# Cross-attention scores in sixteen 32x32 TensorE tiles instead of row quarters, with every engine's order laid out anew

### Which function is being tuned?

```python
def _L0_xattn_ref(q, k, v, mask, ...):          # NH = 16, HD = 8
    Q = split_heads(q @ w_q.T + b_q)
    K = split_heads(k @ w_k.T + b_k)
    V = split_heads(v @ w_v.T + b_v)
    scores = jnp.einsum('bhqd,bhkd->bhqk', Q, K) / np.sqrt(HD)
    scores = jnp.where(mask == 0, -1e9, scores)
    weights = jax.nn.softmax(scores, axis=-1)
    out = jnp.einsum('bhqk,bhkd->bhqd', weights, V)
    ...
    return out @ w_o.T + b_o
```

### Which lines change?

In `scores`, the shifts and the float32 products are cut into 32 columns of weights each, so that all three kinds of product run in 32x32 tiles. A stage then has 16 shift products in place of 4, and 16 float32 products in place of 4; the columns streamed through each of them stay 512. The semaphore `scored` is raised for all four banks in the last turn of the loop (`c == U - 1`). `peaks` stays as it was. `ORDER` is written anew for TensorE, VectorE, ScalarE and GpSimd: nearly the same stages in another sequence, with other banks.

```diff
                 pe.wait_ge(n_placed[j], 32)
-                for i, out in enumerate(outs):
-                    pair = slice(i * RG, i * RG + 2)
-                    pe.matmul(out[:], lift[pair, :], shift_rows[pair, j % ROOMS, :], start=False, stop=False,
-                              tile_position=(i * RG, 0))
-                for i, out in enumerate(outs):
-                    at = slice(i * RG, (i + 1) * RG)
-                    pe.matmul(out[:].rearrange("p (h q) -> p h q", h=HPG), kT[at, j * P:(j + 1) * P],
-                              q_own[at, g % 2, :, b * L:(b + 1) * L], start=False, stop=True,
-                              tile_position=(i * RG, 0)).then_inc(scored, 1)
+                for c in range(U):
+                    for i, out in enumerate(outs):
+                        pair, to = slice(i * RG, i * RG + 2), slice(c * RG, (c + 1) * RG)
+                        pe.matmul(out[to, :], lift[pair, to], shift_rows[pair, j % ROOMS, :], start=False, stop=False,
+                                  tile_position=(i * RG, c * RG))
+                for c in range(U):
+                    for i, out in enumerate(outs):
+                        at, to = slice(i * RG, (i + 1) * RG), slice(c * RG, (c + 1) * RG)
+                        last = pe.matmul(out[to, :].rearrange("p (h q) -> p h q", h=HPG),
+                                         kT[at, j * P + c * RG:j * P + (c + 1) * RG],
+                                         q_own[at, g % 2, :, b * L:(b + 1) * L], start=False, stop=True,
+                                         tile_position=(i * RG, c * RG))
+                        if c == U - 1:
+                            last.then_inc(scored, 1)
```

A part of TensorE's order, from the first `scores` on:

```diff
-        values.3@0 finals.3@6 queries.2@5 scores.00@3417 peaks.20@0625 turn_shifts.1@3 weigh.00@4 turn1.3@1
-        peaks.21@7062 scores.01@3514 turn_raw.00@7 kv_rows.0@0 queries.3@6 scores.10@3251 peaks.30@7460
-        turn_shifts.2@3 weigh.01@2 peaks.31@5137 weigh.10@4 scores.11@2605 turn_raw.01@1 turn_raw.10@4
-        turn_on.00@3 kv_rows.1@7 scores.20@2631 scores.21@0547 turn_on.01@2 turn_shifts.3@6 weigh.11@3
-        weigh.20@1 project.0@2 turn_on.10@6 turn_raw.11@0 turn_raw.20@5 scores.30@3126 scores.31@4705
...
+        values.3@5 queries.2@4 finals.3@1 scores.00@3275 peaks.20@0416 turn_shifts.1@3 weigh.00@2 turn1.3@7
+        peaks.21@0541 scores.01@2673 kv_rows.0@0 queries.3@5 turn_raw.00@4 scores.10@2167 peaks.30@0543
+        weigh.01@2 peaks.31@1607 turn_shifts.2@5 weigh.10@4 scores.11@5321 turn_on.00@6 turn_raw.01@4
+        turn_raw.10@0 kv_rows.1@5 scores.20@7634 scores.21@2105 turn_shifts.3@7 turn_on.01@6 turn_on.10@3
+        weigh.11@7 weigh.20@6 project.0@4 turn_raw.11@2 kv_sums.0@3 scores.30@7614 turn_raw.20@3 weigh.21@0
+        scores.31@5726 turn_on.11@0 turn_raw.21@1 weigh.30@4 project.1@5 turn2.0@0 turn_on.20@3 turn_on.21@7
```

More of the change, by code:

```diff
@@ L65 @@
         taps_sum@0 taps_spectrum@1 spectra.0@2 spectra.1@3 turn0.0@4 turn0.1@5 inverse.0@6 gates.0@7 gates.1@0
[L66 to L69, removed]
@@ L75 @@
[L75 to L79, removed]
@@ L80 @@
[L80 to L89, removed]
+        inverse.1@1 mixes.0@2 keys.0@4 mixes.1@5 finals.0@3 rank_product@7 keys.1@6 finals.1@0 turn0.2@1
@@ new lines @@
+        spectra.2@2 gates.2@5 any_rows@3 turn1.0@4 pen_turn@1 pen_move@0 queries.0@2 spectra.3@6 inverse.2@3
+        peaks.00@4170 peaks.01@2536 mixes.2@4 turn0.3@1 inverse.3@7 turn1.1@0 gates.3@4 finals.2@1 queries.1@2
+        mixes.3@0 peaks.10@5437 peaks.11@1206 turn_shifts.0@5 values.0@4 turn1.2@5 values.1@3 values.2@7
+        values.3@5 queries.2@4 finals.3@1 scores.00@3275 peaks.20@0416 turn_shifts.1@3 weigh.00@2 turn1.3@7
+        peaks.21@0541 scores.01@2673 kv_rows.0@0 queries.3@5 turn_raw.00@4 scores.10@2167 peaks.30@0543
@@ new lines @@
+        weigh.01@2 peaks.31@1607 turn_shifts.2@5 weigh.10@4 scores.11@5321 turn_on.00@6 turn_raw.01@4
+        turn_raw.10@0 kv_rows.1@5 scores.20@7634 scores.21@2105 turn_shifts.3@7 turn_on.01@6 turn_on.10@3
+        weigh.11@7 weigh.20@6 project.0@4 turn_raw.11@2 kv_sums.0@3 scores.30@7614 turn_raw.20@3 weigh.21@0
+        scores.31@5726 turn_on.11@0 turn_raw.21@1 weigh.30@4 project.1@5 turn2.0@0 turn_on.20@3 turn_on.21@7
+        turn_raw.30@1 weigh.31@2 project.2@4 turn_on.30@5 turn_raw.31@6 ffn_hidden.0@3701 turn_on.31@2
@@ new lines @@
+        turn_weight.0@4 turn2.1@6 project.3@3 ffn_hidden.1@7526 lows.0@0 lows.1@1 ffn_out.0@7 turn2.2@3
+        ffn_out.1@5 turn2.3@2 ffn_hidden.2@6017 ffn_hidden.3@3524 turn3.0@6 lows.2@0 turn3.1@1 kv_sums.1@7
+        ffn_out.2@3 features.0@6 features.1@0 lows.3@1 energies.0@5 energies.1@2 ffn_out.3@3 feature_rows.0@4
+        feature_rows.1@6 turn_e.0@0 kv_rows.2@7 turn3.2@1 self_out.0@5 turn_e.1@3 turn_weight.1@0 features.2@4
+        turn3.3@6 self_out.1@2 feature_rows.2@1 features.3@5 energies.2@3 energies.3@4 turn4.0@6 turn_e.2@2
@@ new lines @@
+        lin_queries.0@7 self_out.2@5 turn_e.3@1 kv_rows.3@3 feature_rows.3@6 turn4.1@4 numerators.0@2
+        self_out.3@0 lin_queries.1@7 turn_weight.2@5 lin_out.0@6 turn_weight.3@1 turn_weight.4@4 turn_weight.5@3
+        turn4.2@2 kv_sums.2@7 turn_weight.6@0 lin_queries.2@5 kv_sums.3@1 numerators.1@4 lin_out.1@2 turn4.3@5
+        numerators.2@7 turn_weight.7@6 lin_out.2@4 lin_queries.3@5 numerators.3@7 lin_out.3@2 turn_weight.8@5
+        turn5.0@1 gate_up.00@43 gate_up.01@07 turn5.1@6 gate_up.10@51 gate_up.11@23 turn5.2@6 gate_up.20@74
@@ L90 @@
+        gate_up.21@16 turn_hidden.00@3 turn5.3@0 turn_hidden.01@4 gate_up.30@36 gate_up.31@05 down.0@2
+        turn_hidden.10@6 turn_hidden.11@4 turn_hidden.20@7 down.1@5 turn_hidden.21@6 down.2@4 turn_hidden.30@1
+        turn_hidden.31@7 down.3@3""",
     "vector": """
         value_clears.4 value_clears.5 value_clears.6 phases.0 phases.1 exponents phases.2 phases.3 phases.4
-        phases.5 phases.6 phases.7 stats0.0 state_weights moments0.0 oscillations guard0.0 shift0.0 stats0.1
-        moments0.1 guard0.1 shift0.1 products.0 y_cos.0 products.1 y_cos.1 stats0.2 stats0.3 moments0.2
@@ L94 @@
[L94 to L127, removed]
+        state_weights phases.5 phases.6 phases.7 stats0.0 moments0.0 oscillations guard0.0 shift0.0 stats0.1
@@ new lines @@
+        moments0.1 guard0.1 shift0.1 products.0 y_cos.0 products.1 y_cos.1 stats0.2 stats0.3 split_biases.0
+        moments0.2 moments0.3 masks.0 guard0.2 masks.1 gating.0 split_biases.1 masks.2 value_clears.7 shift0.2
+        add0.0 gating.1 stats1.0 masks.3 moments1.0 guard0.3 guard1.0 w_peaks.0 masks.4 shift1.0 add0.1 stats1.1
+        shift0.3 products.2 moments1.1 w_scales.0 any_copy penT_copy pen_copy y_cos.2 w_peaks.1 guard1.1
+        query_bias.0 products.3 w_scales.1 shift1.1 y_cos.3 w_inverses.0 peak.000 peak.001 peak.002 peak.003
@@ new lines @@
+        peak.010 gating.2 peak.011 peak.012 add0.2 query_bias.1 stats1.2 peak.013 moments1.2 guard1.2 shifts.0
+        shift_rests.0 peak.100 shift1.2 peak.101 peak.102 peak.103 gating.3 peak.110 peak.111 peak.112
+        query_bias.2 add0.3 peak.113 stats1.3 w_inverses.1 shifts.1 moments1.3 shift_rests.1 guard1.3 peak.200
+        shift1.3 peak.201 peak.202 peak.203 w_adding.0 w_peaks.2 peak.210 peak.211 peak.212 peak.213 w_scales.2
+        w_adding.1 shifts.2 shift_rests.2 invert_sums.00 query_bias.3 w_inverses.2 normalize.00 w_taking.0
@@ new lines @@
+        w_taking.1 peak.300 peak.301 peak.302 query_own.20 w_adding.2 peak.303 peak.310 peak.311 peak.312
+        query_own.21 w_taking.2 peak.313 invert_sums.01 query_own.22 query_own.23 normalize.01 invert_sums.10
+        query_own.30 query_own.31 query_own.32 query_own.33 shifts.3 normalize.10 key_features.0 shift_rests.3
+        add1.0 invert_sums.11 invert_sums.20 normalize.11 stats2.0 moments2.0 guard2.0 invert_sums.21
+        normalize.20 apply2.0 normalize.21 add1.1 invert_sums.30 stats2.1 moments2.1 normalize.30 guard2.1
@@ new lines @@
+        invert_sums.31 add1.2 normalize.31 stats2.2 apply2.1 moments2.2 guard2.2 add1.3 stats2.3 moments2.3
+        guard2.3 apply2.2 apply2.3 add2.0 add2.1 stats3.0 stats3.1 moments3.0 guard3.0 moments3.1 key_features.1
+        guard3.1 shift3.0 shift3.1 add2.2 stats3.2 moments3.2 guard3.2 shift3.2 energy_max.0 energy_max.1 add2.3
+        stats3.3 moments3.3 invert.0 guard3.3 shift3.3 self_add.0 stats4.0 moments4.0 invert.1 guard4.0
+        self_add.1 shift4.0 stats4.1 moments4.1 energy_max.2 energy_max.3 guard4.1 key_features.2 shift4.1
@@ new lines @@
+        invert.2 invert.3 self_add.2 query_features.0 stats4.2 moments4.2 guard4.2 reciprocals.0 shift4.2
+        key_features.3 ratios.0 self_add.3 query_features.1 stats4b.0 stats4.3 moments4b.0 moments4.3 guard4b.0
+        guard4.3 reciprocals.1 centre.0 shift4.3 ratios.1 query_features.2 lin_add.0 stats4b.1 stats5.0
+        reciprocals.2 moments4b.1 ratios.2 guard4b.1 moments5.0 centre.1 guard5.0 stats4b.2 lin_add.1
```

(78 more changed lines are left out.)

### What does the profiler show before the change?

How to read it: one execution, slowest core, us unless ns; L and a number is a source line. 1 busy time by engine, 2 the same in 40 slices (tenths; PEclk the granted TensorE clock), 3 DMA queues, 4 the chain that set the end, 5 groups by cost and what they waited for, 6 DMA issues and landing times.

```text
span 159.7 us, 3693 instructions; the slowest of 8 cores (157.8 to 159.7 us)
## 1 busy us (share of the span) xinstructions
PE 134.0 (84%) x1263; PEld 90.8 (57%) x1263; DVE 123.9 (78%) x428; ACT 112.5 (70%) x295; POOL 60.0 (38%) x98
## 2 busy tenths in 40 slices
PE   0298999999889999999999999997693488588883
PEld 0177574657245454748868777786572354355762
DVE  5749899999879984375558265679979999979791
ACT  3646799957986729978986999999727385636450
POOL 6117434830302500042147111422335457764900
PEclk9999999999999999999999999999879659879998
DMA  3998000000000000000000000000000000000003
GB/s 78 215 333 295 18 4 2 2 4 2 2 6 2 4 4 6 7 1 4 0 0 4 2 0 0 4 2 0 0 0 0 0 0 4 2 0 0 2 0 131
DMA packets 2738, 4.56 MB, mean 29 GB/s; under 512 B 736, under 2 KB 1920, under 8 KB 2720
## 3 DMA queue, kind: packets, MB, share of 16 engines
q1 hardware_dynamic: 2720, 4.33, 9.1%
HBM read 3.74 MB, written 0.52 MB: 27 GB/s over the span
## 4 chain that ended last, share of the span: by engine, by line
PE 41%; DVE 31%; ACT 16%; issue 5%; POOL 3%; DMA 1%; DVEq 0%
PE bank L674 5%; PE bank L659 4%; DVE n_st L252 3%; DVE nm L1027 3%; PE bank L719 3%; PE bank L837 3%; PE bank L857 3%; PE bank L627 3%; ACT xn L278 2%; ACT wide L1328 2%; DVE wide L1100 2%; ACT probs L1306 2%; PE bank L502 2%; ACT wide L1339 2%; PE bank L649 2%
## 5 line engine op out<-in xcount | busy, mean ns | idle before, releaser
L268 POOL TENSOR_TENSOR n_rs<-n_ve,neg_half 128x2 f32<-128x2 f32 x28 | 20.2, 725 | 62.6 <-DVE n_ve L263 50.3
L278 ACT ACTIVATE xn<-x,n_nb,n_rs 128x128 f32<-128x128 f32 x40 | 17.5, 491 | 5.7 <-DVE n_nb L272 5.6
L1306 ACT ACTIVATE probs<-bank 120x512 f32<-120x512 f32 x32 | 17.0, 606 | 6.0 <-PE bank L659 5.0
L1027 DVE TENSOR_REDUCE nm<-bank 128x4 f32<-128x480 f32 x32 | 19.2, 647 | 1.6 <-PE bank L627 1.6
L837 PE MATMUL bank<-guT,xT 128*128 128x352 f32 x32 | 13.8, 588 | 4.2 <-ACT xT L1231 4.2
L1231 ACT COPY xT<-bank 128x256 f32<-128x256 f32 x24 | 8.8, 374 | 7.5 <-PE bank L485 7.4
L837 PEld LDWEIGHTS bank<-guT,xT 128*128 128x128 f32 x32 | 7.5, 247 | 9.2 <-issue 5.6
L252 DVE BATCH_NORM_STATS2 n_st<-x 128x6 f32<-128x128 f32 x48 | 11.2, 276 | 0.3
L971 DVE TENSOR_TENSOR x<-bank,x 128x256 f32<-128x256 f32 x12 | 5.0, 420 | 8.1 <-PE bank L700 5.4
L1465 POOL TENSOR_TENSOR x<-x,all_rows 128x256 f32<-128x256 f32 x12 | 8.6, 744 | 1.3 <-ACT xn L278 1.3
L627 PE MATMUL bank<-k_own,one 32*128 32x480 f32 x64 | 8.7, 613 | 0.0
(11 more groups left out here) (217 smaller groups left out, 373.9 us busy)
## 6 DMA issues: line engine op xcount, KB each, us to landing
all_late<-in_all_late SPq DMA_DIRECT2D x1, 755.0 KB, 10.0
all_early<-in_all_early SPq DMA_DIRECT2D x1, 516.0 KB, 7.8
x<-in_x SPq DMA_DIRECT2D x4, 128.0 KB, 5.3
all_rows<-in_all_rows SPq DMA_DIRECT2D x1, 512.0 KB, 8.7
ctx<-in_ctxT SPq DMA_DIRECT2D x1, 512.0 KB, 9.7
out<-x SPq DMA_DIRECT2D x4, 128.0 KB, 1.9
all_first<-in_all_first SPq DMA_DIRECT2D x1, 257.5 KB, 3.1
gu_high<-in_gu_high SPq DMA_DIRECT2D x1, 256.0 KB, 8.3
```

The source lines that it names most:

```text
L268: pool.tensor_tensor(self.rs[:, g, :], self.ve[:, g, :], self.half[:], ALU.pow).then_inc(self.rstd_ready, 1)
L278: last = act.activation(out[:, b, :], x[:, b, :], ACT.Identity, bias=self.nb[:, g, b:b + 1], scale=self.rs[:, g, b:b + 1])
L1027: dve.tensor_reduce(nm[:, g, b, HPG * i:HPG * (i + 1)], banks.of["peak", u][:, 0:HPG * LC].rearrange("p (h k) -> p h k", h=HPG), AX.X, ALU ...
L1306: act.activation(probs[:, j % 2, 4 * i:4 * i + 4, :].rearrange("p h q -> p (h q)"), banks.of["score", u][0:LC, :], ACT.Exp, scale=float(HD ...
```

### How long did it take before?

| | before |
|---|---|
| median of two runs | 161.66 us |
| the profiled execution's own time | 161.51 us |
| its span, slowest core | 159.7 us (the others 157.8 to 159.0) |
| TensorE matmul busy | 134.0 us, 84% |
| VectorE busy | 123.9 us, 78% |
| ScalarE busy | 112.5 us, 70% |
| GpSimd busy | 60.0 us, 38% |
| shares of the chain that ended last | TensorE 41%, VectorE 31%, ScalarE 16%, issue 5% |

### What did the forecast say?

It took TensorE to bound the scores, sharing the limit with ScalarE early. Saving 0.14 us a stage, eight times, is 1.1 us, counted as 0.9, with nothing for the new order: 160.8 us, range 159.3 to 162.7 us.

### Faster or slower?

Faster: a run takes 1.3% less time than it did.

| | before | after |
|---|---|---|
| median of two runs | 161.66 us | 159.54 us (159.45 to 159.64) |
| ratio, 95% interval | | 0.9874 (0.9853 to 0.9896) |
| span of the slowest core in the profile | 159.7 us | 156.6 us |
| median span of the eight cores | 158.4 us | 156.4 us |
| TensorE busy, matmul records | 134.0 us, 1263 | 131.7 us, 1551 |

The kernel is 2.1 us faster, 1.3%. The slowest core's spans differ by 3.1 us because that core of before ran part of its last stretch at a lower clock than its neighbours; the medians differ by 2.0 us, as the times do.

A forecast was written before the change was run, and what follows sets the result against it.

The forecast's parts named there:

- its two main terms: Whole kernel: 0.9 us counted from the 32x32 tiles in scores, and nothing added for the new order, 1.5 us allowed either way.
- TensorE bounds the stretch of the scores: Scores, 56 to 72 us: TensorE sets the pace, busy 7.89 and 8.00 us of two 8 us stretches; VectorE 5.42 and 4.40.
- the wait at the change of tile form goes away: Scores, penalties to shifts: 0.14 us waiting for an empty array disappears; penalties and shifts each take about 0.23 us.
- the products stay near 0.96 us or a little under, since they stream the same columns and sixteen tiles run side by side, as the penalties do: Scores, float32 products in 32x32 tiles: time to the next stage's penalties stays about 0.96 us, with unchanged streamed columns.
- The net of a stage: Each scores stage: some 1.42 us in place of 1.56, 0.14 us saved, eight times 1.1 us, 0.9 us counted.
- The rival that came true in part: Scores products: 32 weight loads for 8, 29 ns each, 0.56 us a stage net, near 166 us; slower by over 2%: 0.07.
- Nearly every stage keeps its place within a few positions, so I add nothing for it, but allow 1.5 us either way: Rewritten ORDER, whole kernel: the larger unknown, counted as no gain, with 1.5 us allowed either way.

### Why was the prediction right or wrong?

The forecast was 160.8 us with a range of 159.3 to 162.7 us; measured were 159.54 us. The gain forecast was 0.9 us and the gain measured 2.1 us. The time lies in the range by luck: its two main terms were both wrong, in opposite directions, and with the new orders alone the kernel took 157.81 us, below the range.

**The main cause.** The kernel is faster because of the new orders and in spite of the new tiles. The new orders with the scores' shifts and products back in row quarters took 157.81 us, 0.9793 (0.9738 to 0.9847) of before's time on the same chip; the old orders with the new tiles took 162.98 us, 1.0105 (1.0054 to 1.0156). So in the time of the slowest core the orders are worth some 3.3 us and the tiles cost some 1.7 us. In the median span of the eight cores, over the same executions, it is 2.2 us and 0.9 us (before 157.9, new orders with row quarters 155.7, old orders with the new tiles 158.8 us); the tiles' 0.9 us is also what the traces show between the first scores and the low-rank feed-forward (0.8 to 0.9 us).

**Right: TensorE bounds the stretch of the scores.** It was busy 7.9 to 8.0 us of 8 from 48 to 80 us before. With the same orders, the stretch from the first scores to the low-rank feed-forward takes 36.7 us with row quarters and 37.5 us with 32x32 tiles.

**Right, with its size: the wait at the change of tile form goes away.** The prediction read 0.14 us between penalties and shifts as the price of going from 32x32 tiles to row quarters. With both in 32x32 tiles the step went from 0.37 to 0.22 us. The Trainium skill, page "TensorEngine Tiling (Array Packing)", section "Key Properties", says that a change of the tiling mode drains TensorE; the trace agrees, with 0.15 us.

**Wrong: "the products stay near 0.96 us or a little under, since they stream the same columns and sixteen tiles run side by side, as the penalties do".** From the first product to the next stage in another form it was 0.96 us and is 1.28 us. The penalties were the wrong model: they are bf16. In the kernel after, the sixteen penalty records of 0.385 us fit into 0.43 us, while the 32 records of the float32 products, 0.59 us each, take 1.34 us in place of 1.03. The weight loads of one products stage, in slices of 0.1 us (busy time and loads under way in each), show how they come:

```profile
57.10:57.20 0.10, 0.01 (x1) 1.00 0.19 39
57.20:57.30 0.10, 0.10 (x13) 1.00 0.00 0
57.30:57.40 0.10, 0.10 (x16) 1.00 0.00 0
57.40:57.50 0.10, 0.10 (x14) 1.00 0.00 0
57.50:57.60 0.10, 0.10 (x14) 1.00 0.00 0
57.60:57.70 0.10, 0.04 (x4) 1.00 0.08 20
```

The 32 loads are spread over 0.4 us. By the starts of its single records, the first product of the sixteenth tile starts 0.31 us behind that of the first: most of them follow 17 ns behind the one ahead, with one longer step of 0.09 us after the eighth. The four row quarters of before start within 0.01 us, and the sixteen bf16 penalty tiles of after 3 ns apart. Since a stage is over when its last tile is, the 0.31 us are added to the streaming; it makes some 13 ns for each of the 24 further loads. Two kernels that compute these products for half of the columns only bear it out: from the products to the next stage it was 0.84 us with 32x32 tiles and 0.53 us with row quarters, so the extra was the same 0.31 us, which rules out that sixteen streams slow one another down. Whether the load itself or the issue of a pair sets the pace was not tried. The Trainium skill, page "TensorE: Matmul & The Clock Gate", section "Measured speedup vs the span model", has a pack of tiles last as long as one product plus about 4 ns for each further tile. For the bf16 penalties the trace agrees (0.385 + 15 x 0.004 = 0.445 us, an estimate from that page; measured 0.43 to 0.44). For the float32 products the measurement differs: 1.03 us with four tiles, 1.34 us with sixteen.

**The net of a stage.** 0.32 - 0.15 = 0.17 us lost, where 0.14 us gained was forecast. It isn't lost everywhere: where another stage that begins in 32x32 tiles follows, no change of form lies between, and it starts earlier (0.90 to 1.12 us after the first product). From a scores stage's penalties to the products of the `peaks` stage behind it, it is 1.91 us before and after (51.09 to 53.00, 50.00 to 51.91), and a pair of scores stages loses 0.13 us in all (3.24 against 3.11). Five of the eight stages stand before another form: 5 x 0.17 = 0.85 us, the 0.8 to 0.9 us that the traces show.

**The rival that came true in part.** The prediction's way to the other side was that 32 loads in place of 8 delay the last tiles, at 29 ns for each further load: 0.70 us a stage. The mechanism was right and the size was off: 0.31 us for 24 further loads is 13 ns each. The 29 ns came from the 64 records of two `weigh` stages (32 products of 128 columns), 1.86 us, which are paced by their streaming: leaving out half of the columns took 0.43 us off the scores' products (0.96 to 0.53 us), and a position of `weigh` streams 8 products of 128 columns, four times as many as these 256, so some 1.7 us of the 1.86 (an estimate from these rows). The price was an upper bound for the loads.

**Wrong: "Nearly every stage keeps its place within a few positions, so I add nothing for it, but allow 1.5 us either way".** This is the step that decided the sign and the size of the result: a term put at nothing because the positions change little. With row quarters kept, the new orders up to the low-rank feed-forward gave 0.9922 (0.9869 to 0.9974) of before's time, those behind it 0.9895 (0.985 to 0.9941), and all of them 0.9793. The allowance of 1.5 us was too small for either measure, 3.3 us in the slowest core's time and 2.2 us in the median span.

**Where the orders gain.** In the late part it is the last feed-forward: from the first `gate_up` to the last `down` 26.6 to 26.8 us in all three kernels with the new late orders, 27.9 to 28.3 us in the three with the old ones. On core 3, `gate_up` waited 3.3 us in four waits for its quantized, turned rows in before, and 1.7 us in three in after (engine, line, what it waited for, us in total, times, longest; L841 is `gate_up`):

```profile
PE bank L841 <- ACT xT L1235: 1.7, 3, 0.6
PE bank L484 <- POOL k_own L336: 1.3, 1, 1.3
PE bank L852 <- POOL k_own L336: 0.5, 2, 0.3
PE bank L861 <- ACT hT L1404: 0.4, 1, 0.4
```

The longest of them, 1.7 us, is gone. But TensorE is not what fills this stretch. The busy times of the engines on core 1 (matmuls, weight loads, VectorE, ScalarE, GpSimd; then the granted clock), first in before:

```profile
128.00:136.00 8.00, 6.97 (x20) 4.02 (x18) 7.86 (x30) 5.66 (x12) 5.62 (x9) 0.79 0.01 2
136.00:144.00 8.00, 5.31 (x22) 3.48 (x23) 7.81 (x26) 4.65 (x12) 5.89 (x8) 1.00 0.00 1
```

and in after:

```profile
128.00:136.00 8.00, 6.64 (x20) 3.90 (x19) 7.87 (x30) 5.80 (x12) 5.26 (x8) 0.80 0.00 0
136.00:144.00 8.00, 6.37 (x28) 4.19 (x29) 7.91 (x25) 4.54 (x13) 6.54 (x8) 1.00 0.00 1
```

VectorE is full in both, so the stretch gets shorter by what VectorE does and waits. From the first `gate_up` to the last `down` it was busy 25.1 us and idle 2.5 in before, 24.5 and 2.0 in after (core 1, the same 77 instructions). One of them took 0.79 us in before, where GpSimd multiplied beside it all the time, and 0.41 us in after, where GpSimd did so for 0.05 us (core 5, before, then after):

```profile
139.15 0.79 DVE L328 SCALAR_TENSOR_TENSOR room_a<-q_own,room_a 128x256 f32<-128x256 bf16 x1
138.30 0.41 DVE L327 SCALAR_TENSOR_TENSOR room_a<-q_own,room_a 128x256 f32<-128x256 bf16 x1
```

That GpSimd is the reason was not tested.

The long wait has a second price, which falls on the slowest core. In the profiles of the three kernels with the old late orders, 6 of 24 cores waited some 1.9 us at the third set of eight `gate_up` products, saw the granted clock fall to 0.50 (the 1.2 GHz level) for 3.4 us within it, and took 4.30 us for it in place of 2.60. (Cores 0 and 2 of before waited as long, and the clock did not fall there.) In those of the three kernels with the new late orders none of 24 did. On the slowest core of before:

```profile
138.01 4.30 PE L837 MATMUL bank<-guT,xT 128*128 128x352 f32 x8 [1.90 <-ACT xT L1231]
```

This goes with the orders being worth more in the slowest core's time than in the median span. The fall of the clock ahead of it, around the first set, isn't the gain: that set took 4.58 us on core 3 in before and 5.03 us in after.

In the early part, the new orders start the scores 1.3 to 1.5 us sooner than in before (0.8 to 1.3 us sooner than in the two other kernels with the old early orders, as before had a stretch at a lower clock there), after the same set of TensorE stages. No one wait carries that: on the slowest core, before had one of 0.33 us for a bank that `peak` still read ahead of `values.0`, and the rest is spread over many small steps. Which of the moved stages does it, in either part, was not isolated; no kernel with a single move was run.

### What carries over to other kernels?

When products are cut into smaller tiles, count the pairs of load and product, not the columns: here, going from 8 to 32 float32 pairs cost 0.31 us a stage whatever was streamed, more than the 0.15 us of the change of tile form that it saved. Before pricing a rewritten order at nothing, look at the stretches outside of the stage that the change is about: which engine is full there, what its instructions take, and which long waits of TensorE stand there. The new orders shortened the last feed-forward, where VectorE is full and not TensorE, by 1.1 us, and took away a wait of 1.3 to 1.9 us, behind which the clock fell on some cores. And when a change has two parts, run the four combinations: here the best kernel was the new orders with the old tiles, 157.81 us.

### What did the runs show of the hardware that was not expected?

- Sixteen bf16 loads of 32x32 weights and their products start within 0.06 us (records of 0.385 us in a group of 0.44 us), while 32 float32 loads of the same shape are spread over 0.4 us, with a pause of 0.09 us after the eighth tile.
- Eight `gate_up` products take 2.60 us where the granted clock is 1.00 (the 2.4 GHz level) and took 5.03 us in the kernel after from 126.9 us on, where it was 0.50 from 124 to 132 us (the 1.2 GHz level). Ahead of that fall TensorE was busy 5.04 of the 8 us from 112 to 120 us, at a clock of 1.00. On the slowest core of before a later set of eight took 4.30 us as well, from 138.0 us on, in two stretches of 4 us with a mean clock of 0.80 and 0.77; on the other core looked at there it took 2.60 us. So the difference of the slowest cores' spans, 3.1 us, is 1.1 us more than that of the medians.
